# Where a gathered pair of expert rows is weighed and summed: on ScalarE and GpSimd, or on VectorE

## The chip, the cores and the metric

The kernel runs on one core of a Trainium2 chip. The metric is the device time of one execution in microseconds; a comparison goes by the median of several runs.

## What is computed

A tower of two layers over 16 sequences of 256 tokens with 256 channels. Layer 0 is an embedding, a softmax attention and a mixture of experts in which each token goes to two of eight experts (with a capacity). Layer 1 is a linear attention over 16 heads with quadratic and exponential features, and a mixture of experts with one expert per token. The change lies where layer 0's expert output is added to the residual, which the linear attention then reads:

```
topv, topi = jax.lax.top_k(logits, K)              # K = 2
gates = jax.nn.softmax(topv, axis=-1)
...
weighted = out * w[..., None]
final = jnp.zeros((N + 1, C), xf.dtype).at[buf.reshape(-1)].add(weighted.reshape(-1, C))
return final[:N].reshape(B, T, C)
```

So per token: h = h + gate0 * row0 + gate1 * row1, where the two rows are those of its two experts.

## The kernel before

All activations are 32-bit. The residual `c.h` stays in SBUF as 32 tiles of 128 tokens x 256 channels. The stage in question is the function `linear`. It goes over 8 pairs of sequences (4 tiles each, `PT` = 4). Each engine runs its own hand-written program; the programs meet in counting semaphores only, and each engine works its queue strictly in order.

A pair has 16 units `u`, one for two heads of one sequence. In each unit TensorE makes the projections of unit u+4 (`products`, L1232), the score matrices of unit u+2 (`scores`, L1244 and L1245) and the values of unit u (`values`, L1259 to L1261). ScalarE makes an exponential and a square of each projection (L1433, L1435). VectorE multiplies the scores by the causal mask (`mask`, L1595) and forms the features of unit u+3 (`features`, L1583, L1588). The score matrices have two sets of PSUM banks, so the scores of unit u+2 wait until the mask of unit u has been applied.

Work of other pairs is put between the units by number. While pair j runs, pair j+1 is prepared (its q, k, v in units 1 to 12), pair j-1 is finished (context and output projection in units 7 and 8, norm 2 in units 10 to 12, its router to the end), pair j-2 is sent to the second experts' rows, and for pair j+2 the residual is completed:

- GpSimd gathers the 8 tiles of expert rows into `yrow` (`fetch`, one indirect DMA per tile, L1124), for the pair j+3, after the sum for pair j+2 has freed `yrow`.
- ScalarE weighs them in units 1 and 2 (`weigh`, L1460), four tiles each.
- GpSimd adds the two halves of `yrow` (L1132) and adds the result to `c.h` (L1136), in `add_experts`, which stands first in its list for a pair.
- VectorE waits for that in unit 12 (`summed`) and takes the statistics of norm 1 (`statistics`, L1616 to L1621); in unit 13 it forms 1/sqrt and the shift (`norm_scale`), and ScalarE normalises in unit 14 (L1443).

GpSimd also scales q and k to unit length (`unit_vectors`, L1149), adds beta for pair j-1 (`add_beta`, L1180, after ScalarE's normalisation L1487) and adds the output bias for pair j+2 (`add_bout`, L1142). `wait_apart` is a wait as an instruction of its own. Pairs 2 to 5 run in a loop of two pairs per turn; pairs 0, 1, 6 and 7 are written out, and ahead of pair 0 stands a start in which pairs 0 and 1 are prepared. Only pairs 0 to 5 complete a residual, since that of pairs 0 and 1 is made in the start.

Of the kernel before, what the change touches and what calls it, by code (L numbers as in the profile page):

```python
# [35 lines left out]
PT = 2 * TT  # L36
# [23 lines left out]
EXP_LO, EXP_HI = 2.061153622438558e-09, 485165195.4097903  # L60
FRONT_STEPS, LINEAR_STEPS, POST_STEPS = 77, 172, 23

# [5 lines left out]
def wait_apart(eng, passed, sem, value):  # L68

    eng.wait_ge(sem, value)
    eng.sem_inc(passed, 1)  # L73
# [932 lines left out]
def linear(nc, c, a):  # L1006
# [7 lines left out]
    with ExitStack() as ctx:  # L1014
# [47 lines left out]
        den = sb("den", [P, TT, HEADS // 2])  # L1062
        SEMS = ("copied weighted rows_summed h_summed length_known norm_known x_ready bout_added x_turned xT_ready qk_made qk_ready v_made v_ready "
                "sq_ready sq_read z_ready z_turned zT_ready "
# [51 lines left out]
        def _(pool):  # L1116
# [11 lines left out]

            def add_experts(j):

                wait_apart(pool, c.passed, s["weighted"], (j + 1) * (2 * PT))
                pool.tensor_tensor(yrow[:, 0:PT, :], yrow[:, 0:PT, :], yrow[:, PT:2 * PT, :], ALU.add)\  # L1132
                    .then_inc(s["rows_summed"], 1)
                wait_apart(pool, c.passed, s["rows_summed"], j + 1)
                hj = pair_tiles(c.h, j)
                pool.tensor_tensor(hj, hj, yrow[:, 0:PT, :], ALU.add).then_inc(s["h_summed"], 1)  # L1136

            def add_bout(j):
# [13 lines left out]
            def refetch(j):  # L1152

                wait_apart(pool, c.passed, s["h_summed"], j)
                fetch(j)
# [27 lines left out]
            def pair(j, place, finish, prepare, after, fetching):  # L1183
                if after:
                    add_experts(j + 2)
                if place:
                    send(j - 2)
                if prepare:
                    unit_vectors(j + 1)
                if fetching:  # L1190
                    refetch(j + 3)
                if place:
                    count_sent(j - 2)
                if finish:
                    add_beta(j - 1)
                if after:
                    add_bout(j + 2)

            fetch(0)
            add_experts(0)  # L1200
            refetch(1)
            add_bout(0)
            unit_vectors(0)
            add_experts(1)
            refetch(2)
# [223 lines left out]
        def _(act):  # L1429
# [24 lines left out]

            def weigh(j, k):

                if k == 0:
                    act.wait_ge(fetched, (j + 1) * (16 * 2 * PT))
                for n in range(k * PT, (k + 1) * PT):
                    act.activation(yrow[:, n, :], yrow[:, n, :], ACT.Copy, scale=gate_now[:, n:n + 1])\  # L1460
                        .then_inc(s["weighted"], 1)

            def squares(j, p):
# [50 lines left out]
            def pair(j, q, place, finish, prepare, after):  # L1514
                early = 0 if prepare else 1
                for u in range(UNITS):
                    if u + LEAD < UNITS or prepare:
                        feature_parts(j, u + LEAD)
                    if place and u == 2:
                        gate_sums(j - 2)  # L1520
                    if after and u in (1, 2):
                        weigh(j + 2, u - 1)
                    if prepare and u in (3, 5):
                        squares(j + 1, u // 4)
                    if finish and u + early == 8:
                        copy_context(j - 1)
                    if finish and u + early == 12:
                        normed2(j - 1)
                    if prepare and u in (10, 12):
                        copy_z(j + 1, u // 12, 1 - q)  # L1530
                    if finish and u + early == 13:
                        copy_x2(j - 1)
                    if after and u == 14:
                        normed(j + 2)
                    if finish and u + early == 15:
                        logits(j - 1)
                    if after and u == 15:
                        copy_x(j + 2)
                    if finish and u + early == 14:
                        copy_logits(j - 1)  # L1540

            for name in ("ex_ready", "pr2_ready", "rows_sent"):
                act.sem_inc(s[name], AHEAD[name])
            for k in two:
                weigh(0, k)
            normed(0)
            copy_x(0)
            squares(0, 0)
            squares(0, 1)
            for k in two:  # L1550
                weigh(1, k)
            copy_z(0, 0, 0)
# [23 lines left out]
        def _(dve):  # L1576
# [45 lines left out]

            def summed(j):
                wait_apart(dve, c.passed, s["h_summed"], j + 1)

# [72 lines left out]
            def pair(j, q, placing, finish, prepare, after):  # L1698
                early = 0 if prepare else 1
                for u in range(UNITS):  # L1700
# [20 lines left out]
                    if after and u == 12:  # L1721
                        summed(j + 2)
                        statistics(j + 2, norm)
# [13 lines left out]
            for name in ("feat_ready", "a_masked", "a_made", "av_made", "ctx_ready"):  # L1737
                dve.sem_inc(s[name], AHEAD[name])
            summed(0)
            statistics(0, norm)  # L1740
# [8 lines left out]
            features(0, 0)  # L1749
            summed(1)  # L1750
            statistics(1, norm)
# [375 lines left out]
```

## Time and profile before

| | us |
|---|---|
| median of 3 runs | 1794.76 (1790.22 to 1795.18) |
| the profiled execution | 1789.64 |
| its span, first to last instruction | 1788.0 |
| busy in it: TensorE / VectorE / ScalarE / GpSimd | 1513.3 / 822.6 / 563.7 / 494.7 |

Times in the trace count from the start of the span. The page cuts the span in 40 slices of 44.7 us and gives for each the busy share in tenths. A view of waits names who was waited for; a view in order of time gives start, length and, in brackets, the idle time before and what ended it. Matmul ends are modelled, so the distance between the starts of like matmuls says more than their lengths.

### The profile page before, as it was taken

Reading aid. Unit: us, or ns where it says so; the run is one execution under the profiler, and the core shown is the slowest. Engines: PE = TensorE matmul, PEld = TensorE weight load, DVE = VectorE, ACT = ScalarE, POOL = GpSimd, SP = SyncE. Lnnn points to the kernel's source line nnn. Section 1 sums busy time; section 2 is a strip of 40 time slices with the busy share of each in tenths; the row PEclk is TensorE's granted clock in tenths of the full one; section 3 lists DMA queues with packets and bytes.
Section 4 is the critical chain, followed back from the end, with each engine's and each line's share of the span. In section 5 each row is a group of like instructions: output and inputs, shape, how many; then the busy total and the mean of one; then the engine's idle time right before and its main releaser. Section 6 shows DMA issues by size and latency. Waiting matters only on the chain. (4 is left out here: it accounts for less than half of the span.)

```text
span 1788.0 us, 23930 instructions
## 1 busy us (share of the span) xinstructions
PE 1513.3 (85%) x7308; PEld 1090.1 (61%) x7309; DVE 822.6 (46%) x2524; ACT 563.7 (32%) x1035; POOL 494.7 (28%) x497
## 2 busy tenths in 40 slices
PE   3788978359999999999279999999999999429995
PEld 2577867326666666666147677676766677316664
DVE  4265645300000000000167788785978786314665
ACT  0233333121222222221153444544354343102332
POOL 5457673300000000000543133241422111102344
PEclk8899989669999999999589999998999998669998
DMA  4301000041122212200100200010100000062331
GB/s 147 115 4 49 25 26 22 20 149 43 68 97 85 66 54 85 85 23 12 59 24 24 95 25 25 25 43 7 48 1 24 24 1 25 24 199 63 97 92 45
DMA packets 62965, 95.93 MB, mean 54 GB/s; under 512 B 13016, under 2 KB 47681, under 8 KB 61858
## 3 DMA queue, kind: packets, MB, share of 16 engines
q1 hardware_dynamic: 44770, 57.75, 10.3%
q0 software_dynamic: 17536, 36.10, 6.3%
q10 hardware_dynamic: 576, 1.05, 0.2%
q8 instruction: 42, 0.69, 0.2%
q14 instruction: 41, 0.34, 0.1%
HBM read 62.98 MB, written 41.20 MB: 58 GB/s over the span
## 5 line engine op out<-in xcount | busy, mean ns | idle before, releaser
L956 PE MATMUL banks<-moe_W,moe_hT 128*128 128x256 f32 x1024 | 225.2, 381 | 5.4 <-ACT moe_hT L975 5.0
L947 PE MATMUL banks<-moe_xT,moe_W 128*128 128x512 f32 x512 | 225.2, 598 | 3.1 <-DVE moe_xT L988 3.1
L956 PEld LDWEIGHTS banks<-moe_W,moe_hT 128*128 128x128 f32 x1024 | 193.2, 190 | 37.1 <-issue 11.5
L1433 ACT ACTIVATE lin_ex<-banks,all_f_shift,all_f_scale 128x512 f32<-128x512 f32 x128 | 99.5, 777 | 268.9 <-PE banks L1232 268.9
L975 ACT ACTIVATE moe_hT<-banks,all_b1T 128x512 f32<-128x512 f32 x128 | 87.7, 687 | 296.5 <-PE banks L947 296.5
L947 PEld LDWEIGHTS banks<-moe_xT,moe_W 128*128 128x128 f32 x512 | 97.9, 192 | 121.2 <-issue 97.2
L445 POOL DMA_INDIRECT early_cat<-in_L_tok_emb_dram,front_row_now x128 | 129.2, 1009 | 81.7 <-issue 45.4
L1232 PE MATMUL banks<-lin_zT,all_omega 128*128 128x512 f32 x256 | 144.5, 648 | 6.0 <-ACT lin_pr L1435 3.9
L919 POOL DMA_DIRECT2D out_moe<-moe_y x16 | 12.2, 759 | 480.6 <-DVE moe_y L1001 480.6
L1001 DVE TENSOR_TENSOR moe_y<-banks,moe_b 128x256 f32<-128x256 f32 x64 | 27.2, 425 | 255.1 <-PE banks L956 255.1
L1595 DVE TENSOR_TENSOR lin_attn<-banks,all_causal 128x768 f32<-128x768 f32 x128 | 122.0, 954 | 20.6 <-PE banks L1261 10.3
L1588 DVE SCALAR_TENSOR_TENSOR lin_feat<-lin_ex,all_f_weight,lin_pr 128x512 f32<-128x512 f32 x128 | 119.3, 932 | 6.0
L1244 PEld LDWEIGHTS banks<-lin_feat 64*128 64x128 f32 x512 | 41.3, 190 | 117.2 <-issue 96.6
L988 DVE COPY moe_xT<-banks 128x512 f32<-128x512 f32 x16 | 11.1, 692 | 209.0 <-PE banks L931 209.0
L1244 PE MATMUL banks<-lin_feat 64*128 64x256 f32 x512 | 94.4, 442 | 14.7 <-DVE lin_attn L1595 14.4
L1259 PE MATMUL banks<-lin_vone,lin_attn 128*128 128x17 f32 x512 | 101.2, 274 | 0.2 <-DVE lin_ctxv L1609 0.2
L1261 PE MATMUL banks<-lin_vone,lin_attn 128*128 128x17 f32 x512 | 99.5, 270 | 0.0
L1260 PE MATMUL banks<-lin_vone,lin_attn 128*128 128x17 f32 x512 | 98.7, 269 | 0.0
L1259 PEld LDWEIGHTS banks<-lin_vone,lin_attn 128*128 128x128 f32 x512 | 79.8, 196 | 15.5 <-issue 1.8
L456 POOL DMA_INDIRECT rows_moe<-front_rows_out,front_slot_i x64 | 62.9, 982 | 78.8 <-DVE front_slot_i L333 59.2
L1261 PEld LDWEIGHTS banks<-lin_vone,lin_attn 128*128 128x128 f32 x512 | 81.7, 201 | 0.0
L1260 PEld LDWEIGHTS banks<-lin_vone,lin_attn 128*128 128x128 f32 x512 | 80.9, 199 | 0.0
(286 smaller groups left out, 2588.8 us busy)
## 6 DMA issues: line engine op xcount, KB each, us to landing
moe_W<-in_L_ffn_W_dram SPq DMA_DIRECT2D x16, 1024.0 KB, 8.9
rows_moe<-early_zeros SPq DMA_DIRECT2D x8, 1024.0 KB, 10.3
moe_x<-rows_moe SPq DMA_DIRECT2D x16, 512.0 KB, 4.0
out_moe<-moe_y POOLq DMA_DIRECT2D x16, 512.0 KB, 3.4
moe_rest<-rows_moe SPq DMA_DIRECT2D x40, 129.0 KB, 2.1
moe_x<-rows_moe SPq DMA_DIRECT2D x40, 128.0 KB, 2.2
all_W<-in_L_ffn_expert_w_dram SPq DMA_DIRECT2D x8, 512.0 KB, 7.7
moe_W<-in_L_ffn_expert_w_dram SPq DMA_DIRECT2D x8, 512.0 KB, 5.9
```

The lines of the kernel that those rows point to most:

```text
L445: pool.indirect_dma_start(c.cat[:, n, EMB_AT[i]:EMB_AT[i] + EMB_D[i]], None, a.emb[i], bass.IndirectOffsetOnAxis(ap=row_now[:, i, n:n + 1] ...
L947: ins = pe.matmul(c.bank[2 + m % 3][:], W1[p][:, k, m * P:(m + 1) * P], xT[g][:, k, :], start=k == 0, stop=k == DC - 1)
L956: ins = pe.matmul(c.bank[6 + t % 2][:, 0:D], hT[g][:, k, t * P:(t + 1) * P], W2[p][:, k, :], start=k == 0, stop=k == HC - 1)
L975: act.activation(hT[g][:, m, :], c.bank[2 + m % 3][:], ACT.Gelu, bias=c.b1T[:, bass.ds((2 * j + p) * HC + m, 1)])\
L1232: pe.matmul(F_BANK, c.omega[:, g, :], zT[parity(q, u)][:, p, g // HALF, :], start=True, stop=True).then_inc(s["f_made"], 1)
L1244: pe.matmul(out[:, 0:T], f[r, T:T + P], f[r, 0:T], start=True, stop=True)
L1259: pe.matmul(out[0], at[:, hh, 0, :], v[:, p, 0, head, :], start=True, stop=True)
L1260: pe.matmul(out[1], at[:, hh, 1, :], v[:, p, 0, head, :], start=True, stop=False)
L1261: ins = pe.matmul(out[1], at[:, hh, 2, :], v[:, p, 1, head, :], start=False, stop=True)
L1433: act.activation(ex[u % RING][:], F_BANK, ACT.Exp, scale=c.f_scale[:], bias=c.f_shift[:])\
L1588: dve.scalar_tensor_tensor(feat[u % RING][:], ex[u % RING][:], c.f_weight[:], pr2[u % RING][:], ALU.mult, ALU.mult).then_inc(s["feat_ready ...
L1595: dve.tensor_tensor(attn[u % AT_RING][:].rearrange("p h b t -> p h (b t)"), a_banks(u)[:, :, 0:3 * P], c.causal[:].rearrange("p b t -> p ( ...
```

## The change

VectorE's program gets `add_experts`, in the place of `summed`: it waits for the gathered rows, and for each of the 4 tiles and each of the two rows does h = row * gate + h in one operation (8 per pair), with a wait for itself after each four. ScalarE's `weigh` and GpSimd's `add_experts` are taken out. In GpSimd's list for a pair the next gathers (`refetch`) move from behind `unit_vectors` to behind `add_beta`, as they now wait for VectorE's unit 12. The count of VectorE's steps in a turn of the loop goes from 172 to 188.

```
-FRONT_STEPS, LINEAR_STEPS, POST_STEPS = 77, 172, 23
+FRONT_STEPS, LINEAR_STEPS, POST_STEPS = 77, 188, 23
...
-            def add_experts(j):
-
-                wait_apart(pool, c.passed, s["weighted"], (j + 1) * (2 * PT))
-                pool.tensor_tensor(yrow[:, 0:PT, :], yrow[:, 0:PT, :], yrow[:, PT:2 * PT, :], ALU.add)\
-                    .then_inc(s["rows_summed"], 1)
-                wait_apart(pool, c.passed, s["rows_summed"], j + 1)
-                hj = pair_tiles(c.h, j)
-                pool.tensor_tensor(hj, hj, yrow[:, 0:PT, :], ALU.add).then_inc(s["h_summed"], 1)
...
             def pair(j, place, finish, prepare, after, fetching):
-                if after:
-                    add_experts(j + 2)
                 if place:
                     send(j - 2)
                 if prepare:
                     unit_vectors(j + 1)
-                if fetching:
-                    refetch(j + 3)
                 if place:
                     count_sent(j - 2)
                 if finish:
                     add_beta(j - 1)
+                if fetching:
+                    refetch(j + 3)
                 if after:
                     add_bout(j + 2)
...
-            def weigh(j, k):
-
-                if k == 0:
-                    act.wait_ge(fetched, (j + 1) * (16 * 2 * PT))
-                for n in range(k * PT, (k + 1) * PT):
-                    act.activation(yrow[:, n, :], yrow[:, n, :], ACT.Copy, scale=gate_now[:, n:n + 1])\
-                        .then_inc(s["weighted"], 1)
...
-                    if after and u in (1, 2):
-                        weigh(j + 2, u - 1)
...
-            def summed(j):
-                wait_apart(dve, c.passed, s["h_summed"], j + 1)
+            def add_experts(j):
+
+                wait_apart(dve, c.passed, fetched, (j + 1) * (16 * 2 * PT))
+                for k in two:
+                    for n in range(PT):
+                        hn = pair_tiles(c.h, j, n)
+                        step(dve.scalar_tensor_tensor(hn, yrow[:, k * PT + n:k * PT + n + 1, :],
+                                                      gate_now[:, k * PT + n:k * PT + n + 1], hn, ALU.mult, ALU.add))
+                    step.wait_apart()
+                dve.sem_inc(s["h_summed"], 1)
...
                     if after and u == 12:
-                        summed(j + 2)
+                        add_experts(j + 2)
                         statistics(j + 2, norm)
...
-            summed(0)
+            add_experts(0)
...
-            summed(1)
+            add_experts(1)
```

In the start, GpSimd's and ScalarE's calls for pairs 0 and 1 go too, and VectorE's `add_experts(1)` stands between the features of units 0 and 1 of pair 0.

VectorE's order in pair 1, from unit 12's context to unit 13's mask (`lin_ctxv` is the context, `all_h` the residual). Before:

```order
L1609 TENSOR_TENSOR lin_ctxv<-banks,lin_den 128x2x128
L1583 TENSOR_SCALAR lin_ex<-lin_ex 128x512
L1588 SCALAR_TENSOR_TENSOR lin_feat<-lin_ex,all_f_weight,lin_pr 128x512
L1616 BN_STATS lin_norm_stats<-all_h 128x6 x4
L1619 BN_AGGR lin_norm_mv<-lin_norm_stats 128x2 x4
L1621 TENSOR_SCALAR lin_norm_var<-lin_norm_mv 128x4
L1595 TENSOR_TENSOR lin_attn<-banks,all_causal 128x768
```

And now:

```order
L1582 TENSOR_TENSOR lin_ctxv<-banks,lin_den 128x2x128
L1556 TENSOR_SCALAR lin_ex<-lin_ex 128x512
L1561 SCALAR_TENSOR_TENSOR lin_feat<-lin_ex,all_f_weight,lin_pr 128x512
L1602 SCALAR_TENSOR_TENSOR all_h<-lin_yrow,lin_gate_now,all_h 128x256 x8
L1589 BN_STATS lin_norm_stats<-all_h 128x6 x4
L1592 BN_AGGR lin_norm_mv<-lin_norm_stats 128x2 x4
L1594 TENSOR_SCALAR lin_norm_var<-lin_norm_mv 128x4
L1568 TENSOR_TENSOR lin_attn<-banks,all_causal 128x768
```

The eight operations stand between unit 12's features and the statistics; the mask of unit 13 comes behind them.

GpSimd's order in pair 1 (`lin_place_now` and `lin_gate_now` hold the rows' places and gates for the gathers that follow them). Before:

```order
L1132 TENSOR_TENSOR lin_yrow<-lin_yrow 128x1024
L1136 TENSOR_TENSOR all_h<-all_h,lin_yrow 128x1024
L1149 TENSOR_TENSOR lin_qk<-lin_qk,lin_rn 128x1024 x2
L1120 COPY lin_place_now<-all_place 128x8
L1121 COPY lin_gate_now<-all_gates 128x8
L1124 DMA lin_yrow<-out_moe,lin_place_now 128x256 x8
L1180 TENSOR_TENSOR lin_rows_out<-all_h,all_beta 128x4x256
L1142 TENSOR_TENSOR all_h<-all_h,all_bout 128x1024
```

And now:

```order
L1140 TENSOR_TENSOR lin_qk<-lin_qk,lin_rn 128x1024 x2
L1171 TENSOR_TENSOR lin_rows_out<-all_h,all_beta 128x4x256
L1120 COPY lin_place_now<-all_place 128x8
L1121 COPY lin_gate_now<-all_gates 128x8
L1124 DMA lin_yrow<-out_moe,lin_place_now 128x256 x8
L1133 TENSOR_TENSOR all_h<-all_h,all_bout 128x1024
```

The two sums are gone, and the gathers stand behind the sum with beta, ahead of the one with the output bias.

## Rows read from the trace of the kernel before

**Rows 1.** The page's slices, tenths busy: TensorE and VectorE.
```profile
PE   3788978359999999999279999999999999429995
...
DVE  4265645300000000000167788785978786314665
```

**Rows 2.** Waits from 900 to 1450: waiter, releaser, us in total, times, longest.
```profile
DVE lin_den L1604 <- PE banks L1261: 41.3, 14, 4.6
...
PE banks L1244 <- DVE lin_attn L1595: 14.3, 18, 2.1
```

**Rows 3.** TensorE in order of time, pair 2: start, length, line, operation, [idle before].
```profile
1103.14 0.71 PE L1244 MATMUL banks<-lin_feat 64*128 64x256 f32 x4
...
1106.40 0.71 PE L1244 MATMUL banks<-lin_feat 64*128 64x256 f32 x4
...
1110.48 0.71 PE L1244 MATMUL banks<-lin_feat 64*128 64x256 f32 x4
...
1124.65 0.71 PE L1244 MATMUL banks<-lin_feat 64*128 64x256 f32 x4
...
1128.99 0.71 PE L1244 MATMUL banks<-lin_feat 64*128 64x256 f32 x4 [1.01 <-DVE lin_attn L1595]
...
1135.20 0.71 PE L1244 MATMUL banks<-lin_feat 64*128 64x256 f32 x4 [2.06 <-DVE lin_attn L1595]
...
1140.95 0.71 PE L1244 MATMUL banks<-lin_feat 64*128 64x256 f32 x4
```

**Rows 4.** All engines in order of time, pair 2, unit 12: VectorE, and GpSimd's L1180.
```profile
1130.04 0.75 DVE L1588 SCALAR_TENSOR_TENSOR lin_feat<-lin_ex,all_f_weight,lin_pr 128x512 f32<-128x512 f32 x1
1130.71 1.40 DVE L1616 BATCH_NORM_STATS2 lin_norm_stats<-all_h 128x6 f32 x4
...
1131.52 2.35 POOL L1180 TENSOR_TENSOR lin_rows_out<-all_h,all_beta 128x1024 f32<-128x1024 f32 x1 [2.40 <-ACT lin_rows_out L1487]
...
1132.67 1.23 DVE L1621 TENSOR_SCALAR lin_norm_var<-lin_norm_mv 128x4 f32<-128x4 f32 x1
...
1134.10 0.96 DVE L1595 TENSOR_TENSOR lin_attn<-banks,all_causal 128x768 f32<-128x768 f32 x1 [0.20 <-DVE lin_norm_var L1621]
```

**Rows 5.** GpSimd and VectorE in order of time, where their operations overlap elsewhere.
```profile
1113.02 4.00 POOL L1149 TENSOR_TENSOR lin_qk<-lin_qk,lin_rn 128x1024 f32<-128x1024 f32 x2 [7.40 <-DVEq L1664]
...
1115.26 2.30 DVE L1588 SCALAR_TENSOR_TENSOR lin_feat<-lin_ex,all_f_weight,lin_pr 128x512 f32<-128x512 f32 x1
...
1167.42 2.35 POOL L1136 TENSOR_TENSOR all_h<-all_h,lin_yrow 128x1024 f32 x1 [0.29 <-POOL lin_yrow L1132]
...
1167.52 2.80 DVE L1588 SCALAR_TENSOR_TENSOR lin_feat<-lin_ex,all_f_weight,lin_pr 128x512 f32<-128x512 f32 x1
```

**Rows 6.** Groups by line, VectorE: busy us, mean ns | idle before; last: ns min/median/max.
```profile
L114 DVE SCALAR_TENSOR_TENSOR lin_rn<-lin_rtmp,lin_rn 128x128 f32<-128x128 f32 x24 | 7.0, 292 | 0.8
...
L1621 DVE TENSOR_SCALAR lin_norm_var<-lin_norm_mv 128x4 f32<-128x4 f32 x11 | 7.2, 655 | 0.4
...
L1621 DVE TENSOR_SCALAR lin_norm_var<-lin_norm_mv x16: 170/171/1410, 880.7 to 1535.4; 128x4 f32<-128x4 f32 x16
```

**Rows 7.** All engines in order of time, the start of the stage, ahead of pair 0.
```profile
870.26 3.30 ACT L1460 ACTIVATE lin_yrow<-lin_yrow,lin_gate_now 128x256 f32<-128x256 f32 x8 [33.83 <-DMA lin_yrow<-out_moe,lin_place_now]
...
878.75 1.41 DVE L1616 BATCH_NORM_STATS2 lin_norm_stats<-all_h 128x6 f32<-128x256 f32 x4 [19.22 <-POOL all_h L1136]
...
913.22 1.40 DVE L1616 BATCH_NORM_STATS2 lin_norm_stats<-all_h 128x6 f32<-128x256 f32 x4
...
919.18 2.07 ACT L1443 ACTIVATE lin_xn<-all_h,lin_shift,lin_norm_rstd 128x256 f32<-128x256 f32 x4
```

**Rows 8.** Stretches: length, busy us (x instructions) of five engines, granted clock, DMA share, GB/s.
```profile
1137.00:1141.00 4.00, 4.00 (x18) 2.67 (x17) 3.72 (x12) 1.20 (x2) 0.00 (x0) 0.57 0.02 6
...
1229.00:1243.00 14.00, 14.00 (x48) 9.56 (x47) 5.23 (x25) 4.12 (x8) 0.00 (x0) 0.52 0.00 1
...
1376.00:1383.00 7.00, 7.00 (x30) 5.11 (x29) 5.19 (x17) 2.71 (x5) 0.00 (x0) 0.52 0.01 2
```

More of the change, by code:

```diff
@@ L1062, in linear @@
         den = sb("den", [P, TT, HEADS // 2])
-        SEMS = ("copied weighted rows_summed h_summed length_known norm_known x_ready bout_added x_turned xT_ready qk_made qk_ready v_made v_ready "
+        SEMS = ("copied h_summed length_known norm_known x_ready bout_added x_turned xT_ready qk_made qk_ready v_made v_ready "
                 "sq_ready sq_read z_ready z_turned zT_ready "
@@ L1199, in _ @@
             fetch(0)
-            add_experts(0)
             refetch(1)
@@ L1203, in _ @@
             unit_vectors(0)
-            add_experts(1)
             refetch(2)
@@ L1543, in _ @@
                 act.sem_inc(s[name], AHEAD[name])
-            for k in two:
-                weigh(0, k)
             normed(0)
@@ L1549, in _ @@
             squares(0, 1)
-            for k in two:
-                weigh(1, k)
             copy_z(0, 0, 0)
```

## The prediction

> **What bounds the kernel now.** I read the page's slices first, then the waits of the attention stage, then TensorE's and VectorE's instructions in order of time. The stage that the change touches (the linear attention, from 857 to about 1550 us) is full of TensorE: its row shows nines there, while VectorE stands at seven to eight tenths [rows 1]. A busy TensorE is a modelled one, so I went on to the waits. Between 900 and 1450 us its score matmuls wait 14.3 us for VectorE's mask, 2.1 us at most at a time, and VectorE in turn waits 41.3 us for TensorE's values [rows 2]. So the two take turns, and the question is who is late in the unit where the new work stands.
>
> The starts of the first score matmul of each unit tell it. A unit with nothing else in it takes 3.26 us (1103.14 to 1106.40). One that also holds a group of eight transposes, as units 7, 10, 12 and 13 do, takes 4.08 (1106.40 to 1110.48). Late in pair 2 the units last 4.34, 6.21 and 5.75 us, and two of the three matmuls are marked as released by VectorE's mask, after 1.01 and 2.06 us of idling [rows 3]. The long one (1128.99 to 1135.20) spans unit 12, where VectorE takes the norm statistics of the pair two ahead, between two masks [rows 4]; in pairs 3 and 4 the same interval is 6.19 and 6.21. VectorE has no idle time there. A score matmul needs the mask of two units before, so what is added between these masks moves the next score matmul by its own length. Nothing later gives it back: from unit 14 on TensorE runs unit after unit at the length of its own work. That is the place where the change puts its eight operations, once in each of pairs 0 to 5.
>
> **The change, part by part.**
>
> **Eight operations on VectorE.** Each reads 256 elements per partition of the gathered rows, a scalar per partition, and the residual, all in SBUF. The same operation at 512 elements takes 0.75 us, the next starting 0.67 us later [rows 4], and at 128 elements 0.292 us [rows 6]. Between them, 256 elements come to 0.44 us, and about 0.37 us from start to start if 0.08 us overlaps as it does at 512. Four in a row are 3 x 0.37 + 0.44 = 1.55 us. After each four VectorE waits for itself, which costs 0.20 us ahead of the mask [rows 4]. So 2 x (1.55 + 0.20) = 3.5 us. It can hardly be under 3.0 (0.33 from start to start, as the four statistics in 1.40 us show) or over 3.9 (no overlap).
>
> **The collision with GpSimd's bias sum.** In pairs 1 to 5 GpSimd adds beta for the pair before (L1180, 2.35 us) when ScalarE has normalised it; in pair 2 this starts at 1131.52, 0.81 us after VectorE began its statistics [rows 4]. What such an overlap does is in two other places: beside GpSimd's scaling of q and k, VectorE's weighting of the features, an operation with two SBUF inputs, lasts 2.30 us in place of 0.75, and beside the sum that the change removes it lasts 2.80 [rows 5]. The four statistics beside L1180 still take 1.40 us, but the small operation behind them takes 1.23 us [rows 4], where its median is 0.171 [rows 6]; over the stretch that excess is 11 x (0.655 - 0.17) = 5.3 us, or 1.07 in each of five pairs [rows 6]. After the change two or three of the eight operations will have started when GpSimd's sum comes; the next one waits for it to end, and the statistics come after it and stall no more. I take + 2.35 - 1.07 = + 1.3 us. The bounds are - 1.07 (the eight keep GpSimd out, and neither stalls) and + 2.35 (the small stall comes all the same).
>
> The GPSIMD Engine Reference of the Trainium skill (Key points) says that GpSimd shares its SBUF interfaces with VectorE and conflicts with VectorE's instructions in a two-port mode or with two SBUF inputs. The eight new ones have two SBUF inputs; by that rule they are hit, and the sum has + 1.3 in each pair; if they behaved like the statistics, which did not stretch, it would have - 1.07. I go with the rows that show the same operation stretched.
>
> So unit 12 grows by 3.5 + 1.3 = 4.8 us in pairs 1 to 5, and by 3.5 in pair 0, where no beta is added: 5 x 4.8 + 3.5 = 27.5 us. Pairs 6 and 7 have none of it.
>
> **What goes.** ScalarE's eight weightings per pair stood in units 1 and 2, beside the q and k matmuls; no unit there is longer than TensorE's work, so nothing is saved. GpSimd's two sums ran some units after: the operation of 2.80 us [rows 5] was stretched by them, but VectorE had been idle for TensorE just before, and the units around it keep their length. Nothing is saved there either; should that slack be gone, it would be a gain of up to 2.05 us in a pair.
>
> **Before the first pair** the chain is bare, and there it does pay. The first gathered rows are there at 870.26, when ScalarE begins to weigh; the statistics start at 878.75 [rows 7], 8.5 us later. With 3.5 us of VectorE they start 5.0 us earlier, and all behind them. But the second pair's sum now also stands on VectorE, ahead of its statistics at 913.22, and ScalarE's normalisation at 919.18, which stands in its queue before the features of unit 3, follows them [rows 7]: 3.5 us come back there. Net between - 5.0 (all of the second sum is hidden behind TensorE's first units) and - 1.5; I take - 2, since ScalarE's queue passes the delay on.
>
> **What moves on GpSimd.** The gathers of the pair three ahead now stand behind add_beta and wait for VectorE's unit 12. Their rows are wanted in the next pair's unit 12, most of a pair later, so this is hidden. What stands behind the gathers is add_bout, which so falls some microseconds later, beside features again; a stall of up to 2.35 us falls there on the start of the next pair, where VectorE has just idled 4.6 us for TensorE [rows 2]. I cost it at nothing; with that cover gone it would be up to 2.35 us in a pair. GpSimd's send, next in its queue, waits for slots much later.
>
> **The clock.** The granted clock falls after these waits. Behind the 2.06 us in pair 2 it averages 0.57 over 1137 to 1141, and in pair 5 0.52 over 7 us [rows 8], that is, mostly the lower of its two levels (1.2 GHz). Part of it costs nothing, since TensorE is then waiting for VectorE's next norm steps; in pair 2 it made a unit of 4.3 into 5.75 [rows 3]. Waits of 7 us in place of 2 make these stretches surer, not necessarily longer. From nothing more to 2 us in each of six pairs; I take + 3 in all.
>
> **Sum.** 27.5 - 2 + 3 = 28.5 us. The profiled execution took 1789.64 us (span 1788.0): 1818. The median of the three runs is 1794.76, 5.1 us above the profiled one, so the same step gives 1823 from there. I write 1820, between the two, about 1.4% slower.
>
> **The rivals.**
>
> *No collision.* GpSimd's sum finds no gap between the eight operations, or the two overlap as with the statistics. Then a pair costs 3.5 - 1.07 = 2.4 us, and 5 x 2.4 + 3.5 - 5 (all of the first chain's gain kept) = 10.5, up to 19 with 3.5 in each pair and - 2: 1800 to 1814. For it: the statistics' 1.40 us beside L1180. Against it: the stretched operations [rows 5].
>
> *The clock pays more.* After the wait TensorE runs each time for long at the lower level, as it did once from 1229 to 1243 us, at 0.52 for 14 us [rows 8], which loses up to 14 x 0.48 = 6.7 us. If half of the six waits bring that, 28.5 + 3 x 6.7 = 49 us, 1836 to 1845. Against it: of the five late waits of before none brought over 7 us of it.
>
> *Faster, or the same.* The point is whether the mask of unit 13 is really what TensorE waits for. If the wait marked there is TensorE's own pace (its ends are modelled), the eight operations fit into the 4.6 us that VectorE idles a little later, no pair grows, and the first chain's 5.0 us and five small stalls of 1.07 stay as gain: 1789.64 - 5.0 - 5.3 = 1779 at the best, 1785 to 1795 with part of it. For it: VectorE is busy under eight tenths. Against it: intervals of 6.2 us where 4.08 are needed, in three pairs running. The Trainium skill's GPSIMD Engine Reference (Key points) also puts VectorE at about twice GpSimd's rate in elementwise work, which speaks for this side. The trace agrees, in the first chain alone, where 8.5 us become 3.5; in the pairs nobody waits for that chain.
>
> **How the numbers follow.** The forecast (1813 to 1831) has 0.58, no collision 0.19, the clock 0.13, and faster or the same 0.10. A measurement of this kernel can tell some 0.3% (5.4 us) from no change: the first three cases are all slower by more, 0.90; the last gives 0.06 within it and 0.04 faster. The range leaves out that last case and the far end of the clock: 1803 to 1838.
>
> **What would show it.** Eight operations of some 0.44 us before each statistics of pairs 0 to 5, one of them stretched to 2 us or more in pairs 1 to 5, and the small operation behind the statistics back at 0.17. The interval of 6.21 us at about 11, the neighbours as they were, and units 1 to 8 unchanged. The first statistics near 874 us. The end of the stage later by some 28 us and the last stage of the same length. I am wrong if TensorE's wait for the mask stays near 2 us, or if the stage loses more than 6 us a pair.

## The result, and the profile after

The changed kernel takes 1856.40 us (median of 4 runs, 1855.98 to 1857.12), the kernel before 1792.49 beside it (4 runs, 1790.15 to 1795.18): a ratio of 1.0356, interval 1.0337 to 1.0376. That is 64 us slower where 25 to 30 were forecast, and beyond the range (1803 to 1838). The profiled execution has a span of 1854.6 us, 66.6 more than before's 1788.0, and a mean granted clock of 0.894 where before has 0.914.

The page's slices of the kernel after, tenths busy (46.4 us each), answer to [rows 1]:

```profile
PE   3788978279999999994698989898988999528996
...
DVE  4254654200000001001556587786868677324665
```

The nines of TensorE's row have gaps between them now. Its waits from 900 to 1520 us (waiter, releaser, us in total, times, longest; compare [rows 2]):

```profile
PE banks L1231 <- DVE lin_attn L1568: 40.7, 15, 6.8
```

The score matmuls wait 40.7 us for the mask, where it was 14.3: 26 us more. That is near the forecast of the waits, and it is not the whole of the 66.6. TensorE in order of time, pair 2, in the units that [rows 3] show (start, length, line, operation, idle before):

```profile
1163.49 0.71 PE L1231 MATMUL banks<-lin_feat 64*128 64x256 f32 x4 [0.23 <-DVE lin_attn L1568]
...
1167.83 0.71 PE L1231 MATMUL banks<-lin_feat 64*128 64x256 f32 x4 [1.01 <-DVE lin_attn L1568]
...
1178.82 1.23 PE L1231 MATMUL banks<-lin_feat 64*128 64x256 f32 x4 [5.18 <-DVE lin_attn L1568]
...
1186.57 0.81 PE L1231 MATMUL banks<-lin_feat 64*128 64x256 f32 x4
```

The interval of unit 12 was 6.21 us and is 10.99 (1167.83 to 1178.82), + 4.78, as forecast. But the one behind it, which was to stay as it was, went from 5.75 to 7.75, and the four matmuls at its start take 1.23 us where they took 0.71. VectorE and GpSimd there, in order of time (compare [rows 4]):

```profile
1168.88 0.75 DVE L1561 SCALAR_TENSOR_TENSOR lin_feat<-lin_ex,all_f_weight,lin_pr 128x512 f32<-128x512 f32 x1
...
1169.55 3.77 DVE L1602 SCALAR_TENSOR_TENSOR all_h<-lin_yrow,lin_gate_now,all_h 128x256 f32 x4
...
1170.36 2.68 POOL L1171 TENSOR_TENSOR lin_rows_out<-all_h,all_beta 128x1024 f32<-128x1024 f32 x1 [14.67 <-ACT lin_rows_out L1466]
...
1173.47 1.67 DVE L1602 SCALAR_TENSOR_TENSOR all_h<-lin_yrow,lin_gate_now,all_h 128x256 f32 x4 [0.15 <-DVE all_h L1602]
...
1175.39 1.41 DVE L1589 BATCH_NORM_STATS2 lin_norm_stats<-all_h 128x6 f32 x4 [0.25 <-DVE all_h L1602]
...
1177.35 0.17 DVE L1594 TENSOR_SCALAR lin_norm_var<-lin_norm_mv 128x4 f32<-128x4 f32 x1
...
1177.72 0.96 DVE L1568 TENSOR_TENSOR lin_attn<-banks,all_causal 128x768 f32<-128x768 f32 x1 [0.20 <-DVE lin_norm_var L1594]
```

The first four operations take 3.77 us beside GpSimd's sum with beta, the second four 1.67 without it: 2.10 us of collision. The small operation behind the statistics is back at 0.17. In each of pairs 1 to 5 one of the eight lasts 2.57 or 2.58 us; in pair 0 and in the start none does. Over the whole execution (ns, min/median/max):

```profile
L1602 DVE SCALAR_TENSOR_TENSOR all_h<-lin_yrow,lin_gate_now,all_h x64: 473/480/2580, 875.7 to 1433.0; 128x256 f32<-128x256 f32 x32, 128x256 f32 x32
```

The start, ahead of pair 0 (all engines in order of time; compare [rows 7]):

```profile
875.68 3.49 DVE L1602 SCALAR_TENSOR_TENSOR all_h<-lin_yrow,lin_gate_now,all_h 128x256 f32<-128x256 f32 x8 [10.94 <-DMA lin_yrow<-out_moe,lin_place_now]
879.40 1.41 DVE L1589 BATCH_NORM_STATS2 lin_norm_stats<-all_h 128x6 f32<-128x256 f32 x4 [0.24 <-DVE all_h L1602]
...
912.94 3.49 DVE L1602 SCALAR_TENSOR_TENSOR all_h<-lin_yrow,lin_gate_now,all_h 128x256 f32<-128x256 f32 x8
...
916.66 1.40 DVE L1589 BATCH_NORM_STATS2 lin_norm_stats<-all_h 128x6 f32<-128x256 f32 x4 [0.24 <-DVE all_h L1602]
...
916.83 1.23 PE L1231 MATMUL banks<-lin_feat 64*128 64x256 f32 x4
...
922.66 2.08 ACT L1430 ACTIVATE lin_xn<-all_h,lin_shift,lin_norm_rstd 128x256 f32<-128x256 f32 x4 [4.46 <-DVE lin_shift L1611]
...
924.79 1.97 PE L340 MATMUL banks<-all_ident,lin_xn 128*128 128x128 f32 x8 [3.38 <-ACT lin_xn L1430]
```

From the arrival of the rows to the first statistics it is now 3.7 us, before 8.5. The rows themselves came 5.4 us later in this execution (875.68 for 870.26), and this varies from one execution to the next (870.1 to 875.7 over the profiled ones). From their arrival to the first score matmul of pair 0 it is 41.2 us, before 47.7. What is new is at the end: TensorE waits 3.38 us for pair 1's normalised input, which VectorE's second eight operations delay. What follows those waits is in the stretches (length, busy us of TensorE, its weight loads, VectorE, ScalarE and GpSimd, granted clock, DMA share, GB/s). After:

```profile
924.00:945.00 21.00, 20.21 (x60) 12.85 (x61) 8.16 (x10) 5.61 (x10) 5.91 (x5) 0.51 0.10 29
999.00:1037.00 38.00, 36.41 (x124) 25.16 (x125) 16.66 (x37) 8.21 (x14) 9.90 (x9) 0.51 0.41 139
1176.00:1187.00 11.00, 8.18 (x32) 6.36 (x34) 8.36 (x27) 1.51 (x3) 8.06 (x8) 0.53 0.33 80
```

And before, the first of these stretches:

```profile
924.00:945.00 21.00, 21.00 (x110) 12.92 (x110) 13.82 (x20) 10.13 (x20) 7.17 (x4) 1.00 0.03 9
```

At 0.51 TensorE is at the lower of its two levels (1.2 GHz) all the time: in the same 21 us it gets through 60 matmul instructions where it was 110, and reads as busy in both. The distances between the first score matmuls of successive units, over all pairs, split the 66.6 us:

| where | us |
|---|---|
| first score matmul of pair 0 (917.91, now 916.83) | -1.1 |
| unit 12's interval, pairs 1 to 5 (7.35, 6.21, 6.19, 6.21, 6.11; now 10.98 to 10.99) | +22.9 |
| the same, pair 0 (4.38, now 8.28) | +3.9 |
| the interval behind unit 12, pairs 0 to 5 (4.25, 4.08, 5.75, 4.33, 4.33, 6.56; now 6.15, 7.41, 7.75, 7.75, 7.75, 7.76) | +15.3 |
| the first four intervals of pair 0 (16.6, now 29.2) | +12.6 |
| the first four of pair 1 (17.3, now 31.5) | +14.2 |
| the first four of pair 4 (28.3, now 23.9) | -4.4 |
| pair 6 (74.2 in all, now 77.3) | +3.1 |

The rows come to 66.5. The first holds the late arrival (+ 5.4) and what the start gains (- 6.5). The two of unit 12 are its waits, 26.8 us. The other rows, 40.8, hold one wait, TensorE's 3.38 us in the first four of pair 0; the rest, some 37 us, is in units where nothing was added.

Pair 6 shows this most plainly. VectorE has none of the eight operations there, and a score matmul late in it waits for the mask as long as before, 0.65 us for 0.64. The interval that begins with it is 7.35 us long now, at a granted clock of 0.53, and was 4.08 at 1.00. Before, then after:

```profile
1447.40 0.71 PE L1244 MATMUL banks<-lin_feat 64*128 64x256 f32 x4 [0.64 <-DVE lin_attn L1595]
```

```profile
1510.81 1.00 PE L1231 MATMUL banks<-lin_feat 64*128 64x256 f32 x4 [0.65 <-DVE lin_attn L1568]
```

Pair 4's first units were at the lower clock before the change too, and are in every kernel tried; why they are less so here was not settled. Elsewhere little changed: from the start of pair 2 to the score matmul ahead of its unit 12's wait it is 65.90 us before and 65.92 after.

### The profile page after: what moved, and what is told of

Its sections match the earlier page's. It is cut to its first block and busy times, and to the rows that moved or that the text cites. A ratio compares the mean times of both kernels' runs of the same rounds, so it can differ in the third digit from the quotient of the medians.

```text
span 1854.6 us, 23933 instructions
## 1 busy us (share of the span) xinstructions
PE 1555.6 (84%) x7308; PEld 1119.3 (60%) x7309; DVE 847.0 (46%) x2588; ACT 539.4 (29%) x971; POOL 455.7 (25%) x481
## 5 line engine op out<-in xcount | busy, mean ns | idle before, releaser
L1219 PE MATMUL banks<-lin_zT,all_omega 128*128 128x512 f32 x256 | 154.5, 689 | 5.2 <-ACT lin_pr L1422 3.2
L1231 PE MATMUL banks<-lin_feat 64*128 64x256 f32 x512 | 101.0, 470 | 40.9 <-DVE lin_attn L1568 40.7
L1561 DVE SCALAR_TENSOR_TENSOR lin_feat<-lin_ex,all_f_weight,lin_pr 128x512 f32<-128x512 f32 x128 | 111.0, 867 | 6.4
L1246 PE MATMUL banks<-lin_vone,lin_attn 128*128 128x17 f32 x512 | 105.3, 282 | 0.2 <-DVE lin_ctxv L1582 0.2
L1248 PE MATMUL banks<-lin_vone,lin_attn 128*128 128x17 f32 x512 | 103.4, 278 | 0.0
L1247 PE MATMUL banks<-lin_vone,lin_attn 128*128 128x17 f32 x512 | 103.0, 278 | 0.0
L1246 PEld LDWEIGHTS banks<-lin_vone,lin_attn 128*128 128x128 f32 x512 | 84.0, 206 | 16.5 <-issue 3.9
L1248 PEld LDWEIGHTS banks<-lin_vone,lin_attn 128*128 128x128 f32 x512 | 86.2, 211 | 0.0
L1247 PEld LDWEIGHTS banks<-lin_vone,lin_attn 128*128 128x128 f32 x512 | 85.8, 210 | 0.0
```

Of the source, the lines that this page charges most:

```text
L1219: pe.matmul(F_BANK, c.omega[:, g, :], zT[parity(q, u)][:, p, g // HALF, :], start=True, stop=True).then_inc(s["f_made"], 1)
L1231: pe.matmul(out[:, 0:T], f[r, T:T + P], f[r, 0:T], start=True, stop=True)
L1246: pe.matmul(out[0], at[:, hh, 0, :], v[:, p, 0, head, :], start=True, stop=True)
L1247: pe.matmul(out[1], at[:, hh, 1, :], v[:, p, 0, head, :], start=True, stop=False)
L1248: ins = pe.matmul(out[1], at[:, hh, 2, :], v[:, p, 1, head, :], start=False, stop=True)
L1561: dve.scalar_tensor_tensor(feat[u % RING][:], ex[u % RING][:], c.f_weight[:], pr2[u % RING][:], ALU.mult, ALU.mult).then_inc(s["feat_ready ...
```

## The experiments

Two theories stood after the result. **The clock:** the waits cost what was forecast, and the rest is TensorE at its lower level behind them. **Work in the way:** the rest is work that the change moved (gathers, sums, ScalarE's order) and that holds up those units. In every kernel below the whole computation is made; where matmuls are added, their results are read by nobody.

### The two places apart

The old start with the new pairs, and the new start with the old pairs. In the first, ScalarE's `weigh` and GpSimd's sums are back ahead of pair 0; in the second:

```
-            summed(0)
+            add_rows(0)
...
-            summed(1)
+            add_rows(1)
```

> Only the start of the stage as in the changed kernel (VectorE adds the rows of pairs 0 and 1); in pairs 0 to 5 ScalarE weighs and GpSimd sums as before. Theory (the second sum in VectorE's queue makes TensorE idle 3.4 us ahead of pair 0's first units, which then run at the lower clock level): 10 to 13 us above before, 1803 to 1806. Rival (the start is neutral or gains, all is lost in the pairs): 1788 to 1793.

> The start of the stage as before (ScalarE and GpSimd), pairs 0 to 5 as in the changed kernel. Theory: the start's part (10 to 13 us) is gone, 1843 to 1847, with unit 12's interval at 10.99 in pairs 2 to 5 and the one behind it at 7.75. Rival: 1855 to 1860.

The new start alone: 1805.85 us beside 1794.83, 1.0078 (1.0044 to 1.0112). The new pairs alone: 1848.96, 1.0303 (1.0250 to 1.0356). That is + 11.0 and + 54.1 by the medians, together 65 where both at once cost 64; the intervals leave 8 to 20 and 45 to 64, and within them the two add up. The second is 2 us above its expectation. With the start alone TensorE's first wait and the stretch behind it are there as in the changed kernel:

```profile
923.00:944.00 21.00, 20.12 (x60) 12.84 (x61) 8.27 (x10) 7.29 (x14) 6.00 (x5) 0.51 0.10 29
```

So the start, forecast at - 2 us, is a loss of 11. With the pairs alone the start of pair 0 is as before (3.60, 3.09, 3.26, 6.68), and the stretch at 1.2 GHz at the start of pair 1 is there all the same, 39 us long:

```profile
987.00:1026.00 39.00, 36.72 (x125) 25.28 (x126) 17.12 (x40) 8.20 (x14) 10.39 (x9) 0.52 0.40 135
```

### The collision with GpSimd

In GpSimd's list for a pair the gathers go ahead of the sum with beta. As they wait for VectorE's eight operations, the sum falls behind these:

```
-                if finish:
-                    add_beta(j - 1)
                 if fetching:
                     refetch(j + 3)
+                if finish:
+                    add_beta(j - 1)
```

> The changed kernel, with GpSimd's refetch ahead of add_beta, so that the sum with beta comes after the eight gathers and no longer beside VectorE's eight operations. Theory (one of the eight waits for GpSimd's sum): their stretched batch of 3.8 us goes to 1.6, unit 12's interval from 10.99 to about 8.7 in pairs 1 to 5, and the time falls by 12 us to about 1844, a little more if the slow stretches get shorter. Rival (the eight are slow by themselves): nothing changes.

1844.09 us beside 1794.83, 1.0274 (1.0234 to 1.0314). VectorE in pair 2, unit 12, in order of time:

```profile
1166.10 1.67 DVE L1602 SCALAR_TENSOR_TENSOR all_h<-lin_yrow,lin_gate_now,all_h 128x256 f32 x4
1167.91 1.67 DVE L1602 SCALAR_TENSOR_TENSOR all_h<-lin_yrow,lin_gate_now,all_h 128x256 f32 x4 [0.15 <-DVE all_h L1602]
...
1169.83 1.41 DVE L1589 BATCH_NORM_STATS2 lin_norm_stats<-all_h 128x6 f32 x4 [0.25 <-DVE all_h L1602]
```

Both fours take 1.67 us now, and from the first to the statistics it is 3.73 us where it was 5.84. Unit 12's interval is 8.88 to 8.89 in pairs 1 to 4 and stays 10.99 in pair 5, which has no gathers to put ahead. So the collision is 2.1 us a pair and the eight operations 3.7. The interval behind unit 12 stays at 7.20 to 7.75: a wait 2.1 us shorter changes little there.

### TensorE kept busy

The changed kernel with 40 unread matmuls of 128 columns on TensorE ahead of the scores in unit 13, that is, in the wait:

```
+            def keep_busy(n):
+                for _ in range(n):
+                    pe.matmul(F_SPARE, c.ident[:], c.ones[:], start=True, stop=True)
...
+                    if after and u == 13:
+                        keep_busy(40)
```

> The changed kernel, with 40 matmuls of 128 columns whose result nobody reads put into TensorE's queue in unit 13 of pairs 0 to 5, ahead of the score matmuls that wait for VectorE. Theory (the loss beyond 4.8 us a pair is TensorE at the lower clock level after its idle): the long interval of unit 12 stays near 11 us, the one behind it goes from 7.75 back to about 4.3, the long slow stretch at the start of pair 1 goes, and the time falls from 1856 to 1822 to 1832. Rival (what is lost behind unit 12 is VectorE or ScalarE still being late there): 7.75 stays and the time stays at 1856 or grows by up to 4 us.

1843.99 us beside 1794.83, 1.0273 (1.0231 to 1.0316): between the two expectations, for a reason that the trace shows. The fillers take 9.1 us, longer than the wait, and unit 12's interval grew to 13.0 to 16.2. Behind it stands what was to be shown: 4.08 or 4.09 us in pairs 1 to 5 where it was 7.41 to 7.76, and pair 1 begins 3.26, 4.08, 3.25, 6.69, its length without a wait. The stretch at the start of pair 0 remained, since nothing was filled there, and so did pair 4's. So the filler was halved, and a second one put in the start's wait:

```
+                    if after and u == 13:
+                        keep_busy(20)
...
+            keep_busy(14)
             turn_x(1)
```

> The changed kernel with 20 unread matmuls ahead of the waiting scores in pairs 0 to 5 (40 were longer than the wait) and 14 in the start, where TensorE waits for pair 1's normalised tile. Theory (all of the loss beyond the waits themselves is the lower clock after idle): unit 12's interval near 11, the one behind it near 4.1, no slow stretch at the start of pairs 0 and 1; before plus the waits of some 25 us, 1812 to 1824. Rival (the clock at the start is set by something else): 1826 to 1838.

1816.70 us (1815.49 to 1817.65) beside 1794.10, 1.0122 (1.0099 to 1.0145). This execution is 5.5 us ahead of the changed kernel's in pair 0 and 15 us in pair 1. The same units as in the first two stretches above, which were at 0.51, are at 1.00 and 0.87:

```profile
918.50:939.50 21.00, 20.85 (x118) 13.62 (x117) 15.23 (x21) 8.87 (x15) 5.91 (x5) 1.00 0.10 29
984.00:1022.00 38.00, 36.85 (x205) 26.11 (x204) 23.80 (x54) 11.88 (x20) 10.49 (x9) 0.87 0.41 139
```

From the first score matmul of pair 0 to that of pair 7 the granted clock is 0.95 in the kernel before, 0.88 after the change and 0.95 with the fillers, in this order:

```profile
917.91:1455.56 537.65, 521.22 (x3105) 373.27 (x3104) 419.84 (x976) 244.00 (x454) 159.97 (x124) 0.95 0.10 30
916.83:1522.24 605.41, 559.32 (x3106) 398.30 (x3105) 442.27 (x1042) 226.06 (x406) 133.75 (x117) 0.88 0.09 27
911.34:1482.29 570.95, 556.70 (x3373) 408.25 (x3372) 442.68 (x1042) 225.35 (x406) 133.97 (x117) 0.95 0.09 29
```

Nothing of the change is undone here, neither VectorE's operations nor GpSimd's order; TensorE only has more to do. It gives back 1856.4 - 1816.7 = 39.7 us of the 64. That is the second theory's end: the units behind the waits were not held up by moved work. What stays, 22.6 us over the kernel before, is in the main the waits: unit 12's interval is still 10.98 to 10.99 in pairs 1, 3 and 4, and 13.3 and 13.4 in pairs 2 and 5, where the fillers outlast the wait. Some 5 us at the start of pair 1 are still lower clock.

### Half of the operations in unit 12

The old start, and in the pairs four of the eight in unit 4 and four in unit 12; in GpSimd's list the sum with beta stands ahead of the gathers, as in the changed kernel:

```
+                    if after and u == 4:
+                        add_experts(j + 2, 0)
+                    if after and u == 12:
+                        add_experts(j + 2, 1)
```

> Start as before; in pairs 0 to 5 VectorE does four of its eight operations in unit 4 and four in unit 12, behind whose sum GpSimd gathers as in the changed kernel. Theory: unit 12's interval is 1.7 us for the four and 1.3 us for the collision above the 6.2 of before, some 9.2; whether the slow stretch behind it is then as long as with eight tells if it goes with the length of TensorE's idle. In all 15 to 18 us for the interval and 10 to 25 for the lower clock, 1818 to 1838. Rival (all that matters is that anything is added in unit 12): as with all eight and the start of before, 1845 to 1852.

1844.61 us beside 1794.10, 1.0270 (1.0242 to 1.0298), at the rival's end. TensorE in pair 2, in order of time:

```profile
1155.57 0.71 PE L1242 MATMUL banks<-lin_feat 64*128 64x256 f32 x4 [1.01 <-DVE lin_attn L1591]
...
1164.74 1.23 PE L1242 MATMUL banks<-lin_feat 64*128 64x256 f32 x4 [3.36 <-DVE lin_attn L1591]
...
1172.49 1.23 PE L1242 MATMUL banks<-lin_feat 64*128 64x256 f32 x4
```

The wait is 3.36 us in place of 5.18 and unit 12's interval 9.17, as worked out. The one behind it is 7.75 again (7.29 to 7.75 in pairs 1 to 5): the price of the lower clock did not shrink with the wait. And the four in unit 4 are not free either: in pairs 2 to 5 the two intervals there went from 3.70 and 6.8 to 4.05 and 7.3, and in pair 2 to 10.0, with a granted clock of 0.66. My expectation had taken both as hidden or in proportion.

### The operations in other units

If unit 12 is the wrong place, a place with slack should beat both kernels. Four were tried, all with the old start and with the gathers where they stood before. In `early`, four of the operations stand in unit 3 and four in unit 4; in `early_stats` the statistics move as well:

```
+                    if after and u == 3:
+                        add_experts(j + 2, 0)
+                    if after and u == 4:
+                        add_experts(j + 2, 1)
+                    if after and u == 5:
+                        statistics(j + 2, norm)
```

> Start as before; in pairs 0 to 5 all eight operations stand in units 3 and 4, where VectorE waits for TensorE, and GpSimd gathers behind unit_vectors as before; the statistics stay in unit 12. Theory (the price is that of the place, unit 12 has no idle time of VectorE): unit 12's interval back at 6.2 or less, 1788 to 1798. Rival (VectorE's total work or its operations' collisions set the price): 1812 or more.

> As the run with the eight operations in units 3 and 4, and the statistics of norm 1 moved from unit 12 to unit 5 too. Theory: unit 12's interval goes to the 4.1 us of TensorE's own work, its idle and most slow stretches behind it go, 1772 to 1786, faster than before. Rival (unit 11's or 13's norm steps hold TensorE all the same): within 1788 to 1797.

`early`: 1810.06 us, 1.0086 (1.0057 to 1.0115). `early_stats`: 1795.02, 0.9995 (0.9976 to 1.0015). Both missed on the slow side, the second inside its rival's range. Unit 12's interval is 6.1 to 6.3 in pairs 1, 2, 3 and 5 of the first, and 4.08 in four of pairs 1 to 5 of the second, so the 2.1 us of before's own wait went there. But in both a wait of some 0.4 us for the mask now stands behind the new operations of pairs 2 to 5. The interval after it, 6.8 us before, is 7.3 at full clock in one of these pairs of `early` and three of `early_stats`; in the others it is 9.0 to 11.6 and 10.0, at granted clocks of 0.56 to 0.81.

In `unit0`, pairs 1 to 5 have all eight in unit 0 and the statistics in unit 3; pair 0 has them in units 3, 5 and 6. In `unit0b`, pair 0 has them in units 3 and 4 and the statistics in 5:

```
+                    if after and u == 0 and not first(j):
+                        add_experts(j + 2, 0)
+                        add_experts(j + 2, 1)
+                    if after and u == 3 and first(j):
+                        add_experts(j + 2, 0)
+                    if after and u == 4 and first(j):
+                        add_experts(j + 2, 1)
+                    if after and u == (5 if first(j) else 3):
+                        statistics(j + 2, norm)
```

> Start as before. In pairs 1 to 5 the eight operations stand in unit 0, where VectorE of the kernel before idles 4.6 us, and the statistics of norm 1 in unit 3; pair 0 has them in units 3, 5 and 6. Theory (the price is that of the place): units 1 to 8 keep TensorE's own length, unit 12's interval goes to 4.1 and the slow stretches behind it go, 1772 to 1788. Rival (VectorE has no place left for 5 us more in a pair; the idle time of unit 0 is itself needed for what follows): 1790 to 1805, with longer intervals in units 1 to 6.

> As the run with the eight operations in unit 0 and the statistics in unit 3, but in pair 0, which lost 10 us there to one slow stretch, the eight stand in units 3 and 4 and the statistics in unit 5, where an earlier run kept pair 0 at 69 us. Theory: pair 0 back at 69 to 71 us, and the time 1780 to 1788, under the kernel before. Rival (the slow stretch of pair 0 moves to another place): 1791 to 1799.

`unit0`: 1795.80 us, 1.0006 (0.9991 to 1.0021). `unit0b`: 1794.65, 0.9984 (0.9964 to 1.0004). Neither can be told from the kernel before, where 6 to 22 us of gain were expected; both are in their rivals' ranges. In the profiled execution of `unit0b`, pairs 2, 3, 5 and 6 are together 5.6 us shorter than before (77.2, 75.4, 75.7, 73.4 for 77.9, 76.6, 78.6, 74.2). Pair 0 gives that back: 78.6 us for 71.1. TensorE late in pair 0, and that stretch:

```profile
970.48 0.71 PE L1242 MATMUL banks<-lin_feat 64*128 64x256 f32 x4 [1.02 <-DVE lin_attn L1591]
...
974.97 1.23 PE L1242 MATMUL banks<-lin_feat 64*128 64x256 f32 x4 [1.16 <-DVE lin_attn L1591]
...
982.72 1.23 PE L1242 MATMUL banks<-lin_feat 64*128 64x256 f32 x4
```

```profile
971.00:1000.00 29.00, 27.84 (x123) 20.94 (x121) 15.62 (x32) 7.44 (x12) 11.30 (x12) 0.59 0.13 37
```

Two waits of about 1 us stand right ahead of 29 us at 0.59. In the kernel before the last four intervals of pair 0 are 7.34, 3.26, 4.38 and 4.25 us; here they are 7.75, 6.15, 7.76 and 4.18. Yet the kernel before has the same two waits in that place, 1.02 and 1.16 us, and behind them only 7 us at 0.54. So their length is not what makes the stretch longer here; what does was not settled. No version tried beats the kernel before by more than can be measured.

### The waits of before, filled

If lower clock behind unit 12 costs the kernel before something too, 9 unread matmuls in unit 13 should make it faster:

```
+                    if after and u == 13:
+                        keep_busy(9)
```

> The kernel before with 9 unread matmuls (2 us) ahead of the scores that wait some 2 us for VectorE in unit 13 of pairs 0 to 5. Theory (waits of 2 us cost it some slow stretches too, which lengthened the interval behind by 1.4 to 3.3 us in pairs 1, 2 and 5): 5 to 9 us faster, 1785 to 1790. Rival (short waits do no harm, the stretches come from elsewhere): the same, 1792 to 1797.

1796.44 us beside 1794.03, 1.0005 (0.9994 to 1.0016), in the rival's range. In the profiled execution the interval behind unit 12 is 4.08 in pairs 3 to 5, but unit 12's own is 9.35, 7.75 and 7.76 there, where it was 6.1 to 6.2. What the filler gives it takes, and how much of before's time is lower clock that could be had back stays open.

## Why the prediction was wrong, by its own steps

**The direction and the place** were right. TensorE waits for the mask of unit 13, and what is put ahead of that mask on VectorE moves the next score matmul by its length. The third rival, that VectorE has room, is out: unit 12's interval grew in all six pairs.

**The eight operations** were put at 3.5 us from the rows at 512 and 128 elements; they take 3.73 to the start of the statistics. One is 0.48 us long, not 0.44. Four of them, 1024 elements a partition, take 1.67 us where GpSimd's sum over as many takes 2.35 [rows 5], 1.4 times as long. The first chain's 8.5 us, in which the prediction saw about twice the rate, held ScalarE's 3.30 us as well [rows 7], so they do not show that figure.

**The collision** was there, and in the form forecast: one of the operations waits for GpSimd's sum and the small operation behind the statistics no longer does. It costs 2.10 - 1.06 = 1.04 us, put at 1.3. The two small misses cancel, which is luck: 3.73 + 2.10 - 1.06 = 4.77 us, forecast 4.8, measured 4.78 in pair 2. Over all six pairs unit 12 grew by 26.8 us, forecast 27.5; pair 1 grew by 3.6 only, as its interval of 7.35 us before was partly lower clock (0.54). The rival without a collision is what `beta_late` builds: its interval is 2.1 us shorter. The GPSIMD Engine Reference of the Trainium skill (Key points) counts VectorE's instructions with two SBUF inputs among those that conflict with GpSimd; the 3.77 us of the first four against 1.67 of the second agree with it.

**What goes, and what moves on GpSimd,** was right at nothing: pair 2 is the same to 0.02 us up to the wait in unit 12, and the fillers alone gave back nearly all that lay beyond the waits.

**The start** was put at - 2 us and costs + 11.0. Its two terms were near: the first chain is 4.8 us shorter up to the statistics (forecast 5.0) and 6.5 up to the first score matmul, and the delay that ScalarE's queue passes on comes back as TensorE's wait of 3.38 us. By these two the start gains some 3 us. The step that failed is that nothing was put on what follows this wait: 21 us at 1.2 GHz, for which the first four intervals of pair 0 are 9 us longer. That makes + 6 in the trace; the rest of the + 11.0, whose interval is 8 to 20, was not located.

**The clock** is the step that failed, and nearly the whole of the miss: "From nothing more to 2 us in each of six pairs; I take + 3 in all." It is 39.7 us by `warm_start`, and some 37 by the distances, 9 of it in the start. The argument was that longer waits make the stretches "surer, not necessarily longer". Surer they are: the interval behind unit 12 is 7.4 to 7.8 us in all of pairs 1 to 5, up to 3.4 more than before. But at the starts of pairs 0 and 1 they are also much longer, 21 and 38 us, where the longest that the prediction had looked at was 14. The rival *the clock pays more* named the mechanism. It took half of six waits at 6.7 us each, and so ended at 1845, still 11 us short (its own sum gives 1838 to 1844 where it says 1836 to 1845). It left out the start, where no wait of TensorE was forecast, and its 6.7 us was too little for pair 1, whose stretch costs 14.2.

**The range** went wrong with it: its upper end was built on the clock at 2 us a pair, though a row at hand had 14 us at 0.52 in a stage whose longest wait for the mask was 2.1. That stretch, at 1229 us, does not stand behind a wait for VectorE, as the rival took it, but at the start of the loop's second turn, where TensorE idles for 2.04 us that the view puts down to no other engine:

```profile
1228.39 1.10 PE L1232 MATMUL banks<-lin_zT,all_omega 128*128 128x512 f32 x2 [2.04 <-issue]
```

An idle of 2.06 us in pair 2 had 4 us at 0.57 behind it [rows 8]. So rows at hand already had like waits with unlike stretches.

## What to carry to other kernels

Where TensorE is the bound, a wait made longer costs its length, and it can cost the units behind it at half the clock: look in the trace of before for how long TensorE runs at the lower level wherever it has idled, and take the longest such stretch as a price that each new wait can have. It is no upper bound: here it was 14 us, and stretches of 21 and 38 came. In this kernel that part was larger (37 to 40 us) than the waits (27 in unit 12, 3.4 in the start). A few unread matmuls in the wait tell the two apart, as long as they do not outlast it, and when work is to leave an engine, the place where it lands counts for more than its length: the same eight operations cost 54 us in unit 12 of the pairs, 16 in units 3 and 4, and nothing measurable in unit 0 with the statistics moved along (the last two with the gathers where they stood before).

## What was not expected of the hardware

- The lower clock was not in proportion to the wait: 7.75 us in the interval behind unit 12 with a wait of 5.18 us, and 7.75 with 3.36. In pair 6 a wait of 0.65 us stood ahead of 7 us at 0.53, and before the change one of 0.64 stood ahead of full clock.
- Being at work did not end a stretch at 1.2 GHz. From 999 to 1037 us TensorE reads as busy for 36.4 of 38 us at 0.51, and its only idle there is the end of the wait ahead; with the fillers the same units stand at 0.87. TensorE: Matmul & The Clock Gate of the Trainium skill (HAM oscillation) tells of a kernel whose bursts between waits each begin at the lower clock. The first score matmuls behind unit 12's waits here do too (1.23 us for 0.71).
- Right ahead of 29 us at 0.59 in `unit0b` TensorE had idled for no more than 1.02 and 1.16 us at a time. With the same two waits the kernel before had 7 us at 0.54, so the waits alone do not set the stretch.
